# Two of eight own x tiles turned by transposing transfers in an 8-core LayerNorm, attention and gated linear kernel

## The diff under test

Own tiles 6 and 7 (`TURNED = 6`) are no longer turned by TensorE. After ScalarE has normalised a tile, it copies its rows to f16 (`rows_hi`, two calls of 128x1024), VectorE writes the f16 remainder by rows (`rows_lo`), and SyncE issues one transposing transfer from SBUF to SBUF for each half of the tile (`turn_hi`, `turn_lo`, 512 KB each). The f16 rows lie in buffers that the gate uses later, two slots deep. TensorE waits for the transfers in `hidden` and `base`. The transfer of 4 KB at the head of the queue (`touch_x`) is gone. The fixed orders of all engines change around this.

```diff
-    MIX_AFTER = (6, OWN)
+    TURNED = 6
+        nat = [g[:, 4 * (n + 1):4 * (n + 2), :].rearrange("p f c -> p (f c)").bitcast(F16) for n in range(2)]
+        nat_hi = [part[:, 0:L] for part in nat]
+        nat_lo = [part[:, L:2 * L] for part in nat]
...
# SyncE
+            def turn_hi(t):
+                sp.wait_ge(s_nhi, 2 * (t - TURNED + 1))
+                sp.dma_start_transpose(yt_hi[:, :, t * P:(t + 1) * P], nat_hi[t % 2]).then_inc(s_thi[t - TURNED], 16)
+
+            def turn_lo(t):
+                sp.wait_ge(s_nlo, 2 * (t - TURNED + 1))
+                sp.dma_start_transpose(yt_lo[:, :, t * P:(t + 1) * P], nat_lo[t % 2]).then_inc(s_tlo[t - TURNED], 16)
-            touch_x()
             load_a(1)
             load_a(0)
             load_first(0, 0)
             load_first(1, 1)
             load_first(0, 1)
             load_first(1, 0)
+            load_b(0)
             load_own(1)
             load_rest(1)
-            load_b(0)
...
             load_own(13)
             load_own(11)
+            load_own(12)
             load_rest(10)
+            turn_hi(6)
+            turn_lo(6)
             load_w(4, 1)
+            turn_lo(7)
+            turn_hi(7)
             load_rest(11)
             load_rest(12)
...
# ScalarE
+            def rows_hi(t, half):
+                act.wait_ge(s_norm, 2 * (t - DVE_NORMS) + half + 1)
+                if t == TURNED and half == 0:
+                    act.wait_ge(s_alo, 4)
+                if t - 2 >= TURNED and half == 0:
+                    act.wait_ge(s_thi[t - 2 - TURNED], 16)
+                a(nat_hi[t % 2][:, half * HL:(half + 1) * HL], (own_cols(t), rest_cols(t))[half], ACT.Copy).then_inc(s_nhi, 1)
...
+            normalise(6)
+            rows_hi(6, 0)
+            rows_hi(6, 1)
+            normalise(7)
+            rows_hi(7, 0)
+            rows_hi(7, 1)
+            hidden_out(4)
...
-            tile_hi(6, 0)
...
-            tile_hi(7, 3)
# VectorE
+            def rows_lo(t, half):
+                dve.wait_ge(s_nhi, 2 * (t - TURNED) + half + 1)
+                if t - 2 >= TURNED and half == 0:
+                    dve.wait_ge(s_tlo[t - 2 - TURNED], 16)
+                cols = slice(half * HL, (half + 1) * HL)
+                v.tensor_tensor(nat_lo[t % 2][:, cols], (own_cols(t), rest_cols(t))[half], nat_hi[t % 2][:, cols], ALU.subtract)\
+                    .then_inc(s_nlo, 1)
...
             mix(0)
+            rows_lo(6, 0)
+            rows_lo(6, 1)
+            rows_lo(7, 0)
+            weights_lo(2, 1)
+            products(2)
+            rows_lo(7, 1)
...
# TensorE
+            def turned_tile(t, high, low):
+                for ready in [s_thi[t - TURNED]] * high + [s_tlo[t - TURNED]] * low:
+                    pe.wait_ge(ready, 16)
...
             mixed_transposes(0)
             base(1, 12, 16, half=1)
             base(2, 0, 2)
-            transposes(6, 0)
-            transposes(6, 1)
-            transposes(6, 2)
+            base(2, 2, 4)
+            base(2, 4, 10)
+            base(2, 10, 16)
             hidden(5)
-            transposes(6, 3)
-            transposes(7, 0)
-            transposes(7, 1)
-            hidden(6)
             lora(0)
             lora(1)
-            transposes(7, 2)
-            transposes(7, 3)
+            hidden(6)
+            reduce(1)
             total(3)
-            base(2, 2, 4)
+            lora(2)
             hidden(7)
-            reduce(1)
-            base(2, 4, 10)
-            base(2, 10, 16)
-            mixed_transposes(1)
             base(3, 0, 4)
-            base(3, 4, 16)
-            lora(2)
             base(4, 0, 2)
             base(4, 2, 6)
+            total(4)
+            mixed_transposes(1)
             base(4, 6, 16)
+            base(3, 4, 16)
```

More of the change, by code:

```diff
@@ L168, in build @@
         s_lo = sem("s_lo")
+        s_nhi = sem("s_nhi")
+        s_nlo = sem("s_nlo")
+        s_thi = [sem(f"s_thi{t}") for t in range(TURNED, OWN)]
+        s_tlo = [sem(f"s_tlo{t}") for t in range(TURNED, OWN)]
         s_ssq = sem("s_ssq")
@@ L215, in tp_index @@
         def tp_index(t, k):
-            return NQ * t + k + len([m for m in MIX_AFTER if m <= t])
+            return NQ * min(t, TURNED) + k + (TB if t == OWN else 0)
         def mix_index(tb):
-            return NQ * MIX_AFTER[tb] + tb
+            return NQ * TURNED + tb
         def pieces(b):
@@ L314, in load_own @@
                     wait_own_free(sp, before)
-                    if before < OWN:
+                    if before < TURNED:
                         sp.wait_ge(s_tp, tp_index(before, NQ - 1) + 1)
@@ L327, in load_rest @@
                 before = t - RESTRING
-                if 0 <= before < OWN:
+                if 0 <= before < TURNED:
                     sp.wait_ge(s_tp, tp_index(before, NQ - 1) + 1)
+                elif 0 <= before < OWN:
+                    sp.wait_ge(s_nlo, 2 * (before - TURNED + 1))
                 elif before >= 0:
@@ L401, in _ @@
+            load_rest(5)
             load_w(2, 1)
-            load_own(5)
-            load_rest(5)
-            load_rest(4)
+            load_own(7)
             load_rest(6)
             load_b(1)
-            load_own(7)
+            load_w(3, 0)
             load_own(6)
+            load_own(9)
+            load_w(3, 1)
+            load_vectors()
             load_own(8)
-            load_w(3, 1)
-            load_own(9)
-            load_w(3, 0)
+            load_w(4, 0)
             load_rest(7)
+            load_rest(8)
@@ L428, in _ @@
             load_own(14)
-            load_own(17)
             load_own(16)
             load_rest(16)
+            load_own(15)
+            load_rest(14)
+            load_rest(17)
+            load_own(17)
             load_rest(15)
             load_rest(18)
+            load_own(18)
             load_rest(19)
-            load_rest(17)
-            load_own(18)
-            load_rest(21)
             load_own(19)
-            load_own(21)
             load_own(20)
             load_rest(20)
-            load_rest(23)
+            load_own(21)
@@ L443, in _ @@
+            load_rest(21)
             load_rest(22)
             load_own(22)
-            load_rest(26)
[L446 to L453, removed]
+            load_rest(23)
+            load_own(23)
+            load_w(5, 0)
+            load_own(25)
+            load_w(5, 1)
+            load_own(24)
+            load_rest(24)
@@ L454, in _ @@
+            load_rest(25)
+            load_rest(27)
+            load_rest(28)
+            load_own(26)
+            load_rest(26)
             load_own(27)
-            load_rest(27)
+            load_rest(29)
             load_own(29)
-            load_rest(28)
-            load_own(30)
             load_own(28)
             load_own(31)
+            load_own(30)
+            load_rest(30)
+            load_w(6, 0)
+            load_rest(31)
+            load_xt(8)
             load_w(6, 1)
-            load_rest(29)
@@ L463, in _ @@
-            load_rest(30)
+            load_w(7, 0)
             load_w(7, 1)
-            load_rest(31)
-            load_w(6, 0)
-            load_xt(9)
+            load_xt(6)
+            load_xt(4)
+            load_xt(2)
+            load_xt(0)
             load_xt(5)
             load_xt(7)
[L470 to L473, removed]
+            load_xt(9)
             load_xt(1)
             load_xt(3)
-            load_xt(2)
-            load_xt(0)
@@ L478, in _ @@
-            store(3)
+            store(4)
             load_xt(11)
             load_xt(10)
-            store(4)
+            load_xt(15)
             load_xt(14)
-            load_xt(12)
+            store(0)
             store(2)
-            load_xt(13)
             store(6)
-            store(7)
+            store(8)
             store(5)
             store(1)
+            load_xt(13)
+            load_xt(12)
             store(9)
-            store(0)
-            load_xt(15)
-            store(8)
+            store(7)
@@ L494, in _ @@
+            store(3)
             store(11)
             store(10)
+            store(12)
             store(13)
@@ L576, in put_together @@
                 if f == 0:
-                    pool.wait_ge(s_lo, tp_index(OWN - 1, NQ - 1) + 1)
+                    pool.wait_ge(s_lo, NQ * TURNED)
+                    for turned in s_thi + s_tlo:
+                        pool.wait_ge(turned, 16)
                 wait_own_free(pool, y_tile(f))
@@ L624, in _ @@
             put_together(8)
+            put_together(9)
+            put_together(10)
+            add_x(0)
             add_x(1)
@@ L792, in _ @@
             tile_hi(1, 3)
+            hidden_out(0)
             normalise(2)
+            tile_hi(2, 0)
+            tile_hi(2, 1)
             weights_hi(1, 0)
@@ L831, in _ @@
             mixed_hi(0)
-            tile_hi(6, 0)
[L833 to L839, removed]
-            diff_squared(2)
-            tile_hi(7, 1)
-            tile_hi(7, 2)
```

(151 more changed lines are left out.)

139 lines of the change are left out of this document (51 added, 88 removed).

## What the kernel has to compute

```python
def _L0_attn_ref(x):              # x: (N=2, C=2048, L=2048), f32
    q = jnp.transpose(x, (2, 0, 1))
    scores = jnp.einsum('lnc,lmc->lnm', q, q) / c ** 0.5
    msg = jnp.einsum('lnm,lmc->lnc', softmax(scores), q)
    return x + jnp.transpose(msg, (1, 2, 0))

def _L0_ffn_ref(x, W_base, b_base, W_router, b_router, lora_A, lora_B):
    base_out = jnp.einsum('bsd,od->bso', x, W_base) + b_base
    logits = jnp.einsum('bsd,ed->bse', x, W_router) + b_router
    weights = sparsemax(logits)   # 8 experts
    h = jnp.einsum('bsd,edr->bser', x, lora_A)      # rank 16
    expert_out = jnp.einsum('bser,bse,ero->bso', h, weights, lora_B)
    return base_out + expert_out

xn = _layernorm(x, axis=-1)
s = _L0_attn_ref(xn)
g = _silu(_L0_ffn_ref(xn, ...))
return x + s * g
```

## The kernel as it stood

| | |
|---|---|
| time, median of 3 runs | 256.51 us (256.38 to 256.77) |
| the profiled execution: its own time | 256.27 us |
| its span, slowest core (all cores 252.1 to 254.5) | 254.5 us |
| TensorE busy | 244.8 us, 96% |
| VectorE, ScalarE, GpSimd busy | 197.3, 177.6, 131.4 us |
| share of TensorE in the chain that ended last | 93% |
| f32 transposes of x (line 1339) in that chain | 5.5% |
| DMA moved | 52.30 MB, mean 206 GB/s |

### One profiled run, no edit

How to read it: one execution, slowest core, us unless ns; L and a number is a source line. 1 busy time by engine, 2 the same in 40 slices (tenths; PEclk the granted TensorE clock), 3 DMA queues, 4 the chain that set the end, 5 groups by cost and what they waited for, 6 DMA issues and landing times.

```text
span 254.5 us, 4878 instructions; the slowest of 8 cores (252.1 to 254.5 us)
## 1 busy us (share of the span) xinstructions
PE 244.8 (96%) x1702; PEld 150.0 (59%) x1702; DVE 197.3 (78%) x373; ACT 177.6 (70%) x307; POOL 131.4 (52%) x225
## 2 busy tenths in 40 slices
PE   8389999999999999999999999999999999999994
PEld 5269999999789744444344343444344444444594
DVE  0167999999899889699897992979984377996571
ACT  2057979897777889966694799939937878235621
POOL 2020334067530513619797873574774906999900
PEclk9959999999999999999999999999999999999999
DMA  5999999994699463997869989689819600029644
GB/s 124 182 374 279 297 248 255 307 195 185 168 160 377 167 126 97 251 274 261 193 230 276 325 211 294 207 185 332 227 24 226 248 3 0 3 68 316 213 149 165
DMA packets 17880, 52.30 MB, mean 206 GB/s; under 512 B 2368, under 2 KB 3008, under 8 KB 17856
## 3 DMA queue, kind: packets, MB, share of 16 engines
q1 hardware_dynamic: 17856, 51.99, 71.9%
HBM read 47.79 MB, written 4.19 MB: 204 GB/s over the span
## 4 chain that ended last, share of the span: by engine, by line
PE 93%; DMA 4%; SPq 1%; DVE 0%; ACT 0%; issue 0%; DVEq 0%
PE z L1474 22%; PE z L1476 21%; PE z L1477 21%; PE hb L1359 6%; PE tp L1339 6%; PE z L1451 4%; DMA xo<-x_nat 4%; PE red L1431 3%; PE hb L1361 3%; PE z L1485 1%; PE z L1487 1%; PE z L1486 1%; PE z L1371 1%; PE tp L1477 0%; PE tp L1476 0%; PE tp L1474 0%
## 5 line engine op out<-in xcount | busy, mean ns | idle before, releaser
L1477 PE MATMUL z<-yt_hi,w_lo 128*128 128x512 f16 (+2 forms) x320 | 103.7, 334 | 0.0
L1476 PE MATMUL z<-yt_lo,w_hi 128*128 128x512 f16 (+2 forms) x320 | 103.7, 334 | 0.0
L1474 PE MATMUL z<-yt_hi,w_hi 128*128 128x512 f16 (+2 forms) x320 | 102.9, 334 | 0.0
L571 POOL TENSOR_TENSOR xo<-xo 128x1024 f32<-128x1024 f32 x16 | 37.5, 2360 | 31.3 <-DVE xo L1116 20.1
L1474 PEld LDWEIGHTS z<-yt_hi,w_hi 128*128 128x128 f16 x320 | 31.1, 99 | 28.3 <-issue 3.4
L1477 PEld LDWEIGHTS z<-yt_hi,w_lo 128*128 128x128 f16 x320 | 31.3, 98 | 25.3
L1476 PEld LDWEIGHTS z<-yt_lo,w_hi 128*128 128x128 f16 x320 | 31.3, 98 | 24.2
L535 POOL TENSOR_SCALAR ve<-mv 128x2 f32<-128x2 f32 (+1 forms) x20 | 7.2, 358 | 58.7 <-DVE mv L960 48.8
L957 DVE BATCH_NORM_STATS2 bn<-xo 128x6 f32<-128x512 f32 x48 | 30.1, 674 | 3.2 <-DMA xo<-x_nat 3.2
L957 DVE BATCH_NORM_STATS2 bn<-xr 128x6 f32<-128x512 f32 x48 | 30.3, 673 | 0.0
L1018 DVE SCALAR_TENSOR_TENSOR w_lo<-w_raw,scale,w_hi 128x1024 f16<-128x1024 f32 (+1 forms) x20 | 23.1, 1169 | 3.7 <-ACT w_hi L679 3.6
(11 more groups left out here) (145 smaller groups left out, 406.1 us busy)
## 6 DMA issues: line engine op xcount, KB each, us to landing
xo<-x_nat SPq DMA_DIRECT2D x31, 512.0 KB, 8.6
xr<-x_nat SPq DMA_DIRECT2D x31, 512.0 KB, 9.3
w_raw<-w_t SPq DMA_DIRECT2D x16, 512.0 KB, 9.4
xr<-x_t SPq DMA_DIRECT2D x16, 256.0 KB, 6.9
out_t<-xo SPq DMA_DIRECT2D x15, 256.0 KB, 4.1
g<-a_t SPq DMA_DIRECT2D x2, 512.0 KB, 6.5
xo<-x_nat SPq DMA_DIRECT2D x2, 256.0 KB, 11.0
xr<-x_nat SPq DMA_DIRECT2D x2, 256.0 KB, 10.8
```

Of the source, the lines that this page charges most:

```text
L571: q.tensor_tensor(second, second, first, ALU.add).then_inc(s_fold, 1)
L1474: mm(out, w_hi[:, w, ks], yt_hi[:, k, cols], start=(k == 0 and (start == 0 or f == GROUPS - 1)), stop=False)
L1476: mm(out, w_hi[:, w, ks], yt_lo[:, k, cols], start=False, stop=False)
L1477: mm(out, w_lo[:, w, ks], yt_hi[:, k, cols], start=False, stop=False)
```

## Measured

About level: a run takes 0.45% more time than it did.

The changed kernel took 257.68 us (median of 20 runs, 256.31 to 259.3), the kernel before 256.66 us beside it (20 runs, 256.03 to 257.52). The ratio is 1.0045, 95% interval 1.0031 to 1.0059: slower, by some 1.1 us. The prediction was 253.6 us. In some executions, whatever the kernel, the cores of one die ran at a lower granted clock, and some were over 1.5% longer than the fastest of their kernel: all ratios, and the times from the fifth experiment on, leave those out.

A forecast was written before the change was run, and what follows sets the result against it. The prediction took TensorE to bound the kernel where the change acts. It summed 256.5 - 3.5 (transposes) - 0.4 (head) + 1.0 (stall for turned tiles) = 253.6 us, range 251.8 to 260.0.

The forecast's parts named there:

- 3.5 us of transposes: On TensorE, the 32 removed f32 transposes of tiles 6 and 7, at 0.109 us each, save 3.5 us.
- TensorE bounds the kernel and what leaves its list leaves the end: TensorE is busy all 15.00 us between 75 and 90 us; work removed there shortens the end, unless a wait replaces it.
- 0.4 us at the head, from the 4 KB transfer: At the queue's head, the 4 KB transfer held up the loads releasing the first tile; its removal saves 0.4 us.
- The wait for turned tiles, put at 1.0 us: TensorE wants tile 7 near 93 us, it lands near 92; the thin margin is allowed 1.0 us of stall.
- The later loads should absorb the four transfers, if they run like a load: Four transfers add 2 MB to DMA engines 0.73 to 0.85 busy; later loads absorb it if transposing runs like a load.
- The strongest way to the other side: Slow transposing transfers hold the queue 8 us each, TensorE waits 8 us, later loads slip: near 261 us; slower overall 0.31.

The follow-up runs named there:

- the fifth experiment: The changed kernel again with no edit, on a chip at full clock, against the kernel before: 259.53 us, ratio 1.0101 (1.0041 to 1.0161).

## Afterwards

### Why the prediction was wrong

**Main cause.** The new order of loads and of VectorE's work, together with the transposing transfers, put waits in front of TensorE that cost as much as the change saved, and more on single cores. TensorE lost 3.5 us of transposes and gained 0.3 us at the head, and in the profiled execution got 5.3 us of new losses in the mean core, 7.1 us in the worst one. (These are times between neighbouring matmuls beyond the usual for their shapes, summed from the trace of each core.) Over the 20 timed runs the mean core was no slower than before (span 253.5 us, for 253.4 to 253.6), and the slowest of the eight, which is the time, was 0.7 us slower (255.7 for 255.0). None of the losses is a wait for a turned tile.

The largest in that execution has one origin: the second half of x tile 7 is loaded behind more transfers and lands at 65.0 to 68.4 us, for 58.4 to 63.9 before, while VectorE now takes its statistics ahead of the routing weights. VectorE stands up to 3.2 us, TensorE 0.7 us in front of the fifth hidden product and up to 2.1 us in front of the mixed transposes, and on one core runs at 1.2 GHz for 3.4 us after that. In a second profiled execution these waits struck three cores of eight, and the slowest core had none of them.

A second part are the transposing transfers, which delay the loads behind them; that costs 0.6 us in the mean core between 100 and 180 us (2.6 us lost, for 2.0 with small transfers in their place), but 3.4 and 1.7 us more on two cores than on the other six, and the slowest of eight cores sets the time. In three profiled executions with these transfers two cores lost 3.4 to 6.4 us in that stretch; in the two with small transfers none lost over 2.2.

Taken away one by one, at full clock, by ratio to the kernel before (the small transfers leave the turning out, so the last two show costs and are no kernels to use):

- the changed kernel: 1.0045 (1.0031 to 1.0059), and 1.0101 (1.0041 to 1.0161) in a second measurement;
- with that half of tile 7 loaded early: 1.0031 (0.9990 to 1.0072);
- with the transposing transfers replaced by small ones: 1.0013 (0.9987 to 1.0039);
- with both: 0.9960 (0.9945 to 0.9975).

Both together are worth 0.85% against the first measurement, 2.2 us, clear of the noise. Of each alone it is less sure: the early half of tile 7 is worth 1.4 us (0.6 to 2.1) where the small transfers are in place, and is not clear of the noise without them; the small transfers alone are worth 0.8 us (0.1 to 1.6). An ordinary copy of the same 512 KB was not run, so how much of the second part is the transposing, and how much the 2 MB, is open.

**TensorE bounds the kernel and what leaves its list leaves the end: right as far as it goes.** The list did get shorter by 32 matmuls, and with both causes away the time fell. But the condition in the same sentence, unless a wait takes its place, decided the case.

**0.4 us at the head, from the 4 KB transfer: right.** The load that TensorE starts from is issued 0.5 us earlier (2.1 us for 2.6) and lands earlier by nearly as much in the mean of eight cores (12.2 us for 12.6), and the first base product starts at 28.8 us for 29.1. The first transpose starts 0.8 us earlier (19.7 us for 20.5), but the rest of that is four warm-up matmuls moved behind it, which saves nothing.

**The wait for turned tiles, put at 1.0 us: wrong, it is zero.** The prediction had tile 7 wanted at 93 us and landed at 92. On the slowest core it landed at 91.5 us and was wanted at 98.9; over the eight cores tile 7 landed at 88.5 to 93.3 us and was wanted at 94.0 to 98.9, with 1.0 us as the least margin. The landing was well judged; the demand came later than forecast, in part because the waits ahead of it had pushed TensorE back.

**The step that failed.** The sum took 3.5 and 0.4 us off and put 1.0 us back, for the wait for turned tiles. This 1.0 us was the only loss in it, and stood where the new operation is. The diff also reordered the loads and VectorE's list between 26 and 76 us, and the prediction took that stretch as it was. There the losses grew by 3.3 us in the mean (26 to 76 us, 0.5 to 3.8), nearly all of what the transposes gave, and in a second profiled execution of the same kernel by 1.9 us (0.5 to 2.4). The rows of the kernel before gave the warning: a 512 KB load landed 11.5 us after its issue in the first 100 us, so a load that is moved a few places back in a full queue moves a tile by microseconds. A wait of 0.7 us at 37 us on all cores fell to 0.3 us with the statistics and the load of the first half of tile 2 moved ahead again, but that was tried only on a chip with its clock held down, where other waits came up; so its price is open.

**The later loads should absorb the four transfers, if they run like a load: wrong.** They do not run like a load. In the trace of core 1 they are 8,192 packets of 256 bytes at 26 ns, 13.2 us of all 16 engines, 3.3 us for each 512 KB; a load of 512 KB in 4 KB packets is 128 packets at 223 ns in the kernel before, 1.8 us. The first load behind them landed at 94.9 us in the mean, and at 88.3 us with small transfers in their place: 6.6 us. Of these, 5.4 us are that it was issued later (89.3 us for 83.9), because the transfers held the one queue. Over the whole kernel the queue's share rose from 71.9% to 78.4%. The Trainium skill says in Advanced Engine Details and Errata, X-Bar Transpose (TRN2), that transposing transfers on this chip are as fast as ordinary ones. This trace disagrees, with 3.3 us for 1.8 us, and the measurement decides.

**The strongest way to the other side: right in direction, wrong in its main term.** It had transfers several times slower than a load, each holding the queue for some 8 us, so that TensorE waits 8 us for tile 7 and the later loads slip. The transfers are 1.8 times slower, all four together held SyncE's queue for 12.6 to 16.5 us, and no wait for tile 7 came; but the later loads did slip.

**What stays open.** With both causes away 1.2 us are gained of the 3.9 us that the prediction counted as saved. The traces of that kernel have 2.6 us of losses in the mean core above the kernel before, 1.2 of them between 26 and 60 us. Which of the remaining moves in the orders makes them was not settled: the one run with the statistics of tile 2 put back had its clock held down, and the wait moved elsewhere on two of four cores. Two kernels with the old order up to 72 us were slower than the kernel before (ratios 1.0093 and 1.0165), because the rows of tile 7 on VectorE waited for ScalarE and held up what TensorE wanted; so the new operation does need another order behind that point, and how much it is worth in the best one is open.

### What to carry to other kernels

When work leaves the bound engine and the diff also moves loads and helper operations, price every moved load from its landing in the trace and every moved operation from who waits for it, ahead of the new operation as well as behind it. An engine that takes its list in order turns one late load into a wait for everything behind it, on the bound engine too. With eight cores the slowest one is the time: a change that adds waits to one or two cores in a run costs their size, however good the mean is (the mean core span was 253.4 to 253.6 us before and 253.5 changed, the slowest of eight 255.0 and 255.7).

### What the runs showed of the hardware

- A transposing transfer from SBUF to SBUF of 512 KB took 3.3 us of all 16 DMA engines, in packets of 256 bytes at 26 ns each, and 1.4 to 4.6 us on the issuing queue of the slowest core; there it landed 4.6 to 8.2 us after its issue.
- After a TensorE wait of 2.1 us the granted clock fell to half (1.2 GHz) for 3.4 us on one core of the changed kernel, and for 3.4 or 6.8 us on all cores of the kernel with a 3.4 us wait; three other cores of the changed kernel with a wait of 2.1 us kept full clock.
- On one chip the kernel before took 277.8 us, at a mean clock of 0.91, where it took 256.8 us at 0.99 on two others. There the kernel with small transfers, and zeros in two of its eight own tiles, was granted 0.92 to 0.96, and kernels with real data 0.89 to 0.92; no run separates the zeros from the transfers.
